# A VectorE pass of the feed-forward block takes its elements in another order

### Which function is being tuned?

```python
def act_qdq(x):                       # 16-bit integers with one scale for the whole tensor
    qmax = 2.0 ** 15 - 1.0
    scale = jnp.maximum(jnp.max(jnp.abs(x)) / qmax, 1e-12)
    return jnp.clip(jnp.round(x / scale), -qmax - 1.0, qmax) * scale

x = act_qdq(x)
up = act_qdq(x @ lpbq_dequant(w_up).T)
gate = act_qdq(x @ lpbq_dequant(w_gate).T)
sig = fixed_qdq_u16(jax.nn.sigmoid(gate))
gate = act_qdq(gate * sig)            # "gated values": their integers are what the changed pass makes
o = act_qdq(gate * up)
return o @ lpbq_dequant(w_down).T
```

### Which lines change?

The pass multiplies the same 128 x 3 x 448 integers by the same scale and writes them to the same places. Both access patterns are given in the order (m, t, a) in place of (m, a, t): element t of the first 224 columns of a row, then element t + 224, then t + 1, and so on. The elements are four bytes wide, in SBUF, on both sides.

```diff
             def glu_integers(g, h):
                 wait(dve, h_done, g * 2 + (h - 1))
-                dve.tensor_scalar(glu_q[h], half_of(products_of_U, g, h), tiny["glu_inv"][:, 0:1], None, ALU.mult)\
-                    .then_inc(glu_q_done, 1)
+                dve.tensor_scalar(glu_q[h].rearrange("p m (a t) -> p m t a", a=2),
+                                  half_of(products_of_U, g, h).rearrange("p m (a t) -> p m t a", a=2),
+                                  tiny["glu_inv"][:, 0:1], None, ALU.mult).then_inc(glu_q_done, 1)
```

### What did one profiled run look like?

One profiled execution on the slowest core, in us unless ns is written; L12 is line 12 of the kernel. 1 busy time (PEld: TensorE's weight loads), 2 busy tenths in 40 slices (PEclk: granted clock), 3 DMA queues, 4 the chain that ended last, 5 costly groups with the idle time before them and its releaser, 6 DMA issues. The chain is left out here.

```text
span 1170.7 us, 28351 instructions
## 1 busy us (share of the span) xinstructions
PE 1021.1 (87%) x7826; PEld 839.7 (72%) x7826; DVE 986.5 (84%) x2175; ACT 889.3 (76%) x3030; POOL 465.3 (40%) x396
## 2 busy tenths in 40 slices
PE   1468999999999999999999999998759999897598
PEld 1346777777778777777778777776538988786598
DVE  6324998999999999999999999999754579989698
ACT  1356987998899889998899889987534579654695
POOL 0122543444434534444444443453310037587243
PEclk9879998999999999999999999999968999999799
DMA  6234766766676767776677667664500000000133
GB/s 169 60 93 139 200 166 159 191 179 181 164 189 177 185 165 183 183 184 177 171 186 178 183 163 190 172 183 115 143 12 1 1 1 0 1 1 1 48 106 98
DMA packets 138144, 149.15 MB, mean 127 GB/s; under 512 B 17282, under 2 KB 137826, under 8 KB 138088
## 3 DMA queue, kind: packets, MB, share of 16 engines
q1 hardware_dynamic: 136128, 148.04, 47.5%
q10 hardware_dynamic: 1960, 0.42, 0.4%
HBM read 94.47 MB, written 53.94 MB: 127 GB/s over the span
## 5 line engine op out<-in xcount | busy, mean ns | idle before, releaser
L577 POOL TENSOR_TENSOR Ph<-Px 125x448 f32<-125x448 f32 x128 | 147.1, 1149 | 295.5 <-ACT Px L669 295.5
L661 ACT ACTIVATE Px<-score,nmax_h 125x112 f32<-125x112 f32 x512 | 173.4, 377 | 35.1 <-DVE nmax_h L846 35.0
L650 ACT ACTIVATE Ps<-score,nmax_s 112x112 f32<-112x112 f32 x512 | 175.4, 415 | 0.1
L584 POOL TENSOR_TENSOR Ps<-Ps,rZs 112x896 f32<-112x896 f32 x64 | 107.8, 1703 | 92.7 <-DVE rZs L890 92.7
L846 DVE TENSOR_REDUCE nmax_c<-score 125x8 fp32r<-125x896 f32 x128 | 136.7, 1068 | 6.3 <-PE score L1137 6.2
L650 ACT ACTIVATION_READ_ACCUMULATOR Ps<-score,nmax_s 112x1 f32 x512 | 138.1, 270 | 0.0
L1137 PE MATMUL score<-QxS,KxS 96*125 96x224 f32 x768 | 134.2, 298 | 4.5 <-ACT Px L669 1.9
L669 ACT ACTIVATE Px<-score 125x896 f32<-125x896 f32 x128 | 119.9, 937 | 20.6 <-PE score L1148 13.6
L1160 PE MATMUL outX<-Px,Vn 125*32 125x224 f32 x1536 | 107.0, 367 | 15.0 <-DVE Vn L832 14.9
L1137 PEld LDWEIGHTS score<-QxS,KxS 96*125 96x125 f32 x768 | 104.1, 192 | 22.2 <-issue 13.5
L661 ACT ACTIVATION_READ_ACCUMULATOR Px<-score,nmax_h 125x1 f32 x512 | 118.4, 231 | 0.0
(11 more groups left out here) (225 smaller groups left out, 3103.1 us busy)
## 6 DMA issues: line engine op xcount, KB each, us to landing
KxS<-Kx_parts SPq DMA_DIRECT2D x192, 187.5 KB, 4.0
Kx_parts<-Kx SPq DMA_DIRECT2D x64, 375.0 KB, 3.8
ctx_in<-in_ctx SPq DMA_DIRECT2D x32, 375.0 KB
KsS<-Ks_parts SPq DMA_DIRECT2D x192, 56.0 KB, 2.1
QsS<-Qs_parts SPq DMA_DIRECT2D x96, 112.0 KB, 2.5
QxS<-Qx_parts SPq DMA_DIRECT2D x192, 56.0 KB, 3.2
Ks_parts<-Ks SPq DMA_DIRECT2D x32, 224.0 KB, 5.9
Qs_parts<-Qs SPq DMA_DIRECT2D x32, 224.0 KB, 2.2
```

The costliest lines, as they stand in the source:

```text
L577: pool.tensor_tensor(Ph[p][:], Px[u % NPX][:, :, 0:L // 2], Px[u % NPX][:, :, L // 2:L], ALU.add)\
L584: pool.tensor_tensor(Ps[:, h, :], Ps[:, h, :], rZs[:, h].rearrange("q (h o) -> q h o", o=1).broadcast_to([L, OCT, L]), ALU.mult)\
L650: ins = act.activation(Ps[:, g, :], score[slot][0:L, h // QUAD, (h % QUAD) * L:(h % QUAD + 1) * L], ACT.Exp, bias=nmax_s[:, g:g + 1], accu ...
L661: ins = act.activation(Px[u % NPX][:, h, :], score[SLOT_OF[f"C{u}"]][0:C, h // QUAD, (h % QUAD) * L:(h % QUAD + 1) * L], ACT.Exp, bias=max ...
```

### How long did it take before?

| what | us |
|---|---|
| median of 3 runs | 1172.6 |
| the profiled execution's own time | 1172.56 |
| its span | 1170.7 |
| PE busy | 1021.1 (87%) |
| DVE busy | 986.5 (84%) |
| ACT busy | 889.3 (76%) |
| POOL busy | 465.3 (40%) |
| L1595, the changed pass, x16, first and last start | 1023.0, 1080.3 |
| L1595, min / median / max of one | 0.909 / 2.558 / 2.610 |

### What was expected?

The prediction took VectorE's pass and GpSimd's product, in series, to bound the last stage, with slack on TensorE. The pass's working part grows from 0.71 to 1.35 us, 0.64 more in 16 passes: 10.2 us, giving 1182.8 us, range 1174 to 1188.

### What happened to the run time?

The edit cost 1.4% of the run time.

The changed kernel took 1188.96 us (median of 6 runs, 1186.18 to 1192.87) beside 1172.97 us for the kernel before in the same comparison (1171.65 to 1176.86): ratio 1.014, 95% interval 1.0119 to 1.0161. It is 16.0 us slower, outside the range of 1174 to 1188 that was predicted.

What follows compares the result with a forecast made beforehand.

Steps and rivals of the forecast that it cites:

- The loop (product, pass, product), with all 16 passes on the path: Last feed-forward stage: GpSimd's product and the VectorE pass run in series, so 0.64 us more in each of 16 passes counts.
- The pass goes on making two elements a step: VectorE pass: type, memory and element count stay, so the two-element mode and the wait for GpSimd stay; working part 0.71 us.
- A jump at each element costs a factor of 1.9: VectorE pass: each 896-byte jump takes an estimated 1.9 steps in place of one, so 0.71 us becomes 1.35.
- The change removes no element and adds none: VectorE pass: the 1344 elements stay, only input and output jumps are new; 0.64 us more a pass, 10.2 us in all.
- The way to the other side: Last stage: jumps end the two-element mode, the pass takes 1.54 us beside GpSimd, kernel 1165 us; chance 0.12.
- The shorter drain: End of the last stage, in the faster case: with the shorter period it ends the stage some 8 us sooner.

### Why was the prediction wrong?

The forecast was 1182.8 us, 10.2 us above the kernel before, with a range of 1174 to 1188. Measured were 1188.96 us, 16.0 us above.

**The main cause of the 16 us.** The VectorE pass `glu_integers` makes its 1344 elements two at a step (a free one takes 0.91 us, and 1.60 us where it made one at a step), and it stands still while GpSimd multiplies, so what it does behind each product lies on the path, 16 times. This working part grew from 0.71 to 1.80 us (from 1.59 to 1.80 over the stage). Two factors make it up, and each was measured without the other. The order has three outermost rows, which cannot be halved: with adjacent pairs taken in three rows, where the jumps cost nothing, the part was 0.96 us (kernel 1175.12 us). Every element stands alone: with single elements again 224 apart, but in 224 rows of 6, the part was 1.39 us (1182.0 us). The factors multiply: 0.71 us x (0.96 / 0.73) x (1.39 / 0.71) = 1.83, beside 1.80 measured, where 0.73 is the part with adjacent pairs in 112 rows of 6 pairs (1172.7 us, as before). If a step makes two elements and three rows take the steps of two, the numbers are, for each step: 0.71 / 672 = 1.06 ns before, 0.96 / 896 = 1.07 ns with three rows, 1.39 / 672 = 2.07 ns with jumps, 1.80 / 896 = 2.01 ns with both.

**The loop (product, pass, product), with all 16 passes on the path: right for 14 of the 16.** The forecast put the whole added time of every pass on the path. It read the loop from the pass that ends 0.71 us behind GpSimd's product in each period of 4.0 us. In the changed kernel the pass ends 1.80 us behind it and the period averages 5.01 us. The stage grew by 15.0 us and not by 16 x 1.09 = 17.4: the two passes at its head, which partly run while GpSimd has nothing to do yet, put the end of the second product only 0.96 us later (8.66 us from the start of the stage in place of 7.70), and the 14 others cost 14.0 us, 1.0 each, as their ends lie 1.59 to 1.80 us behind the product, 1.73 in the mean, where they lay 0.72 behind it.

**The pass goes on making two elements a step: right.** It still waits for GpSimd: one pass had been under way for 1.97 us when the product ended, longer than a free one takes in all (1.94), and had 1.80 us yet to go. The Trainium skill, Vector Engine (DVE) Microarchitecture Reference, section 5.1, names for this mode one source, both sides in SBUF, and outermost counts that are even, or odd and equal on both sides. The traces agree: three rows on both sides, with steps of 224 elements, kept it.

**A jump at each element costs a factor of 1.9: near, and in part luck.** This estimate had no row of this kernel behind it. It gave 1.35 us for the working part and 1182.8 us for the kernel. Single elements in 224 rows of 6, where only the jumps were added, had 1.39 us, a factor of 1.96, and 1182.0 us. But the last pass of the stage, with TensorE and ScalarE idle, had 1.17 us in place of 0.72, a factor of 1.6; what makes the difference is not shown. It is the second of two adjacent elements that makes a jump free: pairs over the same distances took 1172.7 us.

**The step that failed: "The change removes no element and adds none", with the factor of 1.9 put on 0.71 us.** The forecast counted elements and took the number of steps to stay with them. The number of elements stayed, the number of steps did not. The term of the sum should have been 0.71 x (896 / 672) x 1.9 = 1.80 us, which is what the trace shows, and 16 times the difference to 0.71, on the 1172.6 us of the forecast, would have given 1190.0 us, 1.0 us above the measured 1189.0. Before, the 3 x 448 contiguous elements cost what 112 rows do, which halve evenly; the new order makes three rows of 448 the outermost loop, and the times fit one side that works on two of them, 896 steps, while the other has one. The Trainium skill, Vector Engine (DVE) Microarchitecture Reference, section 5.1, states that the first port takes the larger half of an odd outermost count. The run with adjacent pairs in three rows agrees, at 0.96 us against 0.73. With this term the sum lies above 1188, where the range ended.

**The way to the other side exists, but not by this order.** The prediction gave it 0.12 and 1165 us: the mode ends, the pass runs beside GpSimd. With pairs in three rows on the input and two on the output (the integers landed in another order, so the kernel did not compute the layer) the pass took 1.60 us beside the running product and the kernel 1167.56 us, 5.0 us less than before. The stage then goes by TensorE, 3.60 us a period; the gain was 5 us and not the 8 forecast, so that size was off. The shorter drain that the 8 counted on did not come: from the start of the last product to the end of the stage it was 4.60 us in this run and in the kernel before. The changed kernel has three rows on both sides, and there the mode stayed. One pair of unequal counts was run, so that any two unequal counts end the mode is not shown.

### What carries over to other kernels?

Where an instruction handles two elements per step, look at the count of the outermost loop before the inner strides: the times here fit a pattern that is split between two sides by whole rows of it. Three rows cost a third more (0.73 to 0.96 us); other odd counts were not run. Jumps were free where each landed on two adjacent 4-byte elements, and cost a factor of 1.6 to 2.0 where it landed on one. And where such a pass stands in series with GpSimd, the slower one-element mode may be the better one: 1.60 us beside the product beat 0.71 us behind it, by 5 us in 16 passes, in a kernel that did not keep the order of the integers. An order that ends the mode and keeps them in their places was not run.

### What did the runs show of the hardware?

- The split by rows: with adjacent elements, 896 steps for three rows and 672 for 112 rows or one contiguous run fit the times at the same 1.06 to 1.09 ns a step. With single elements 896 steps for three rows and 672 for 224 rows fit at 2.01 and 2.07 ns.
- Three rows in and two rows out ended the two-element mode, and with it the pass's wait for GpSimd: passes of 1602 to 1616 ns beside products of 3.1 us.
- The price of a jump at each element changed within the stage: with 224 rows the pass ended 1.34 to 1.42 us behind the product in 12 passes, and 1.26 and 1.17 us in the last two, when TensorE had no work left (three rows: 1.70 to 1.80, then 1.60 and 1.59). With adjacent elements it was 0.71 to 0.73 throughout. The cause is open.
- Distances had no price of their own in pairs: 6 elements and 224 elements both ran at 1.07 to 1.09 ns a step. For single elements only distances near 224 were run. Whether the price of single elements is the reading side's or the writing side's was not tried.
